# Down projection by seven products of 2 by 2 blocks

## The edit

A step of the down projection becomes 7 products of 4 matmuls. Weight blocks and blocks of `hid` are added first: five weight sums a step and five sums of `hid` for each of 32 pairs of groups, on VectorE. Two sets of four banks take turns. In a step, M3, M4 and M6 are copied out of their banks by ScalarE while M5, M2 and M7 go on adding to these banks; GpSimd adds up the copies into one part of `g_sb`, and VectorE adds the four banks as before. What two parts still lack is put in once, after the last block.

```diff
 def down(t, b, op):
-    for hf in range(2):
-        for x in range(2):
...
-            for kc in range(8):
-                ins = t.matmul(bank[4 + n % 4][:], wt[:, (8 * x + kc) * 128:(8 * x + kc + 1) * 128],
-                               hid[:, kc, hf * 512:(hf + 1) * 512], start=(kc == 0), stop=(kc == 7))
-            ins.then_inc(s_dn, 1)
+    odd, even = hid[:, 1:8:2, :], hid[:, 0:8:2, :]
+    set4 = 4 * (1 - op % 2)
+    for r in down_order(op):   # M3 M4 M6 M1 M5 M2 M7; step 0: M3 M5 M4 M1 M2 M6 M7
+        bk, ws, x = {M1: (0, wsum[0][:, half], hs1[:]), M3: (1, wsum[1][:, half], even[:, :, 0:512]),
+                     M4: (2, wsum[2][:, half], odd[:, :, 512:1024]),
+                     M7: (3, wsum[3][:, half], odd[:, :, 0:512]),
+                     M5: (1, wt[:, 1536:2048], hs5[:]), M2: (2, wt[:, 0:512], hs2[:]),
+                     M6: (3, wsum[4][:, half], even[:, :, 512:1024])}[r]
+        first = r in (M1, M3, M4, M6)
+        if r in (M1, M3, M4, M7, M6):
+            t.wait_ge(s_dws, 5 * n + dws_order(op).index(r) + 1)
...
+        if r in (M5, M2, M7):
+            t.wait_ge(s_dsn, 3 * n + {M5: 1, M2: 2, M7: 3}[r])
...
+        for kc in range(4):
+            if op == 0 and kc == 3:
+                if r in (M3, M4):
+                    t.wait_ge(s_hp, pool_h(j) - (1 if r == M3 else 0))
+                else:
+                    t.wait_ge(s_hs, 5 * j + {M5: HS5, M1: HS1, M2: HS2, M7: HA12, M6: HA21}[r] + 1)
+            ins = t.matmul(bank[set4 + bk][:], ws[:, kc * 128:(kc + 1) * 128], x[:, kc, :],
+                           start=(first and kc == 0), stop=(kc == 3), skip_group_check=True)
+        ins.then_inc(s_dp, 1)
+def down_pool(p, b, op):
...
+    p.tensor_tensor(sn3[:], sn3[:], sn4[:], OP.add).then_inc(s_de, 1)
...
+    p.tensor_tensor(sn3[:], sn3[:], sn6[:], OP.subtract).then_inc(s_de, 1)
+    p.wait_ge(s_acc, 4 * n + 1)
+    p.wait_ge(s_de, 3 * n + 2)
+    p.tensor_tensor(g_part(op, "22"), g_part(op, "22"), sn3[:], OP.add).then_inc(s_de, 1)
...
+def down_scalar(sc, b, op):
...
+    for r, sn, bk in ((M3, sn3, 1), (M4, sn4, 2), (M6, sn6, 3)):
...
+        sc.activation(sn[:], bank[4 * (1 - op % 2) + bk][:], AF.Copy).then_inc(s_dsn, 1)
+def down_wsum(v, b, op, r):                 # b11, b21, b12, b22: 128x512 each
...
+    v.tensor_tensor(wsum[x][:, half], in0, in1, f).then_inc(s_dws, 1)
+def next_wsum(v, b, op, r):
+    if op + 1 < 8:
+        down_wsum(v, b, op + 1, r)
+    elif b + 1 < NBLK:
+        weight_sum(v, 8 * b + 8, (M1, M3, M4, M7, M6).index(r))
+def hid_sums(v, j):                         # 128x512 bf16 each
...
+    v.tensor_tensor(hs5[:, c, :], h11, h12, OP.add).then_inc(s_hs, 1)
+    v.wait_ge(s_hp, pool_h(j))
+    v.tensor_tensor(hs1[:, c, :], h11, h22, OP.add).then_inc(s_hs, 1)
+    v.tensor_tensor(hs2[:, c, :], h21, h22, OP.add).then_inc(s_hs, 1)
+    v.wait_ge(s_hs, 5 * j + 3)
+    v.tensor_tensor(h21, h11, h21, OP.subtract).then_inc(s_hs, 1)
+    v.wait_ge(s_hs, 5 * j + 1)
+    v.tensor_tensor(h12, h12, h22, OP.subtract).then_inc(s_hs, 1)
+def down_vector(v, b, op):
+    next_wsum(v, b, op, M3)
+    next_wsum(v, b, op, M4)
+    for x, bk, r, nxt in (("22", 0, M1, M6), ("12", 1, M5, M1), ("21", 2, M2, None), ("11", 3, M7, M7)):
...
+            v.tensor_tensor(g, g, bank[set4 + bk][:], OP.add).then_inc(s_acc, 1)
+        if nxt is not None:
+            next_wsum(v, b, op, nxt)
+    if b == NBLK - 1 and op >= 1:
+        down_finish(v, op - 1)
 def group_vector(v, i, r):
+    if r == M4 and not up and i % 8:
+        hid_sums(v, j - 1)
```

More of the change, by code:

```diff
@@ L80, in at @@
             return nc.alloc_sbuf_tensor_at(name, shape, dt, offset=base + off)
-        O_XN, O_RING, O_CONST, O_S, O_T = 0, 36864, 61440, 69632, 94208
-        O_SNAP, O_G, O_H, O_GSB, O_X = 104448, 110592, 118784, 135168, 200704
+        O_XN, O_RING, O_CONST, O_S, O_T = 0, 36864, 61440, 69120, 93696
+        O_SNAP, O_G, O_H, O_GSB, O_X = 103936, 110080, 118272, 134656, 200192
         xn = at("xn", O_XN, [128, 16, EXT], BF16)
@@ L109, in build_program2 @@
         hid = at("hid", O_H, [128, 8, TOK], BF16)
+        hs1 = at("hs1", O_X, [128, 4, 512], BF16)
+        hs2 = at("hs2", O_X + 8192, [128, 4, 512], BF16)
+        hs5 = at("hs5", c0 + 2688, [128, 4, 512], BF16)
         g_sb = at("g_sb", O_GSB, [128, 16, TOK], F32)
@@ L113, in build_program2 @@
         st_q = [at(f"st_q{i}", O_G + 2048 * i, [128, TOK], BF16) for i in range(2)]
-        st_k = [at("st_k0", O_G + 4096, [128, EXT], BF16), at("st_k1", O_X + 9088, [128, EXT], BF16)]
+        st_k = [at("st_k0", O_G + 4096, [128, EXT], BF16), at("st_k1", O_X + 8192, [128, EXT], BF16)]
         ck_t = at("ck_t", O_H, [128, EXT], F32)
@@ L128, in build_program2 @@
         p_t = [at(f"p_t{i}", o_att + 58496 + 1024 * i, [128, 4, 128], BF16) for i in range(6)]
-        o_buf = [at(f"o_buf{i}", O_X + 4992 + 2048 * i, [128, TOK], BF16) for i in range(2)]
+        o_buf = [at(f"o_buf{i}", O_X + 4096 + 2048 * i, [128, TOK], BF16) for i in range(2)]
         u_at = [O_S, O_S + 8192, o_att + 44160, o_att + 52352]
@@ L190, in build_program2 @@
         s_hp = sem("hid_by_pool")
-        s_dn = sem("down_done")
+        s_hs = sem("hid_sums_done")
+        s_dws = sem("down_wsums_done")
+        s_dp = sem("down_product_done")
+        s_dsn = sem("down_snap_done")
+        s_de = sem("down_summed_by_pool")
         s_acc = sem("down_added")
+        s_gs = sem("down_shared_added")
+        s_fin = sem("down_finished")
         s_osb = sem("o_loaded")
@@ L250, in build_program2, with down_order, dws_order, ws_order @@
                 names[i, e] = n_dv
+        def down_order(op):
+            return (M3, M5, M4, M1, M2, M6, M7) if op == 0 else (M3, M4, M6, M1, M5, M2, M7)
+        def dws_order(op):
+            return (M3, M4, M1, M7, M6) if op == 0 else (M3, M4, M6, M1, M7)
+        def ws_order(i):
+            return (M3, M4, M6, M1, M7) if i >= 8 and i % 8 == 0 else (M1, M3, M4, M7, M6)
+        def dp_n(b, op, r):
+            return 7 * (8 * b + op) + down_order(op).index(r) + 1
+        DONE = 7 * 8
+        HS5, HS1, HS2, HA21, HA12 = range(5)
+        def g_part(op, x):
+            return g_sb[:, 2 * op + (x in ("12", "22")), (512 if x in ("21", "22") else 0):][:, 0:512]
         def act_n(j, x):
@@ L260, in pool_g, with down_snaps @@
             return pool_h(j - 1) + (1 if x == "11" else 2)
+        def down_snaps(op):
+            return (gate[2], gate[0], gate[1]) if op % 2 else (snap1, snap3, snap4)
         def load_u(s, i):
@@ L402, in load_w @@
                 b, op = (o - W_FFN) // 24, (o - W_FFN) % 24 - 16
-                p.wait_ge(s_dn, 32 * b + 4 * (op + 1))
+                p.wait_ge(s_dp, dp_n(b, op, M2))
+                p.wait_ge(s_dws, 5 * (8 * b + op + 1))
             elif o >= W_FFN:
@@ L465, in group_pool @@
                     if j % 4 == 0 and j >= 4:
-                        p.wait_ge(s_dn, 32 * (j // 4))
+                        p.wait_ge(s_dp, DONE * (j // 4))
                     if j == 0:
@@ L475, in group_pool @@
                 load_w(p, w_group(i) + 1 + NRING)
+        def down_pool(p, b, op):
+            n = 8 * b + op
+            sn6, sn3, sn4 = down_snaps(op)
+            p.wait_ge(s_dsn, 3 * n + 2)
+            p.tensor_tensor(sn3[:], sn3[:], sn4[:], OP.add).then_inc(s_de, 1)
+            p.wait_ge(s_dsn, 3 * n + 3)
+            p.wait_ge(s_de, 3 * n + 1)
+            p.tensor_tensor(sn3[:], sn3[:], sn6[:], OP.subtract).then_inc(s_de, 1)
+            p.wait_ge(s_acc, 4 * n + 1)
+            p.wait_ge(s_de, 3 * n + 2)
+            p.tensor_tensor(g_part(op, "22"), g_part(op, "22"), sn3[:], OP.add).then_inc(s_de, 1)
+            if b == NBLK - 1:
+                p.wait_ge(s_acc, 4 * n + 4)
+                p.wait_ge(s_de, 3 * n + 3)
+                p.tensor_tensor(g_part(op, "11"), g_part(op, "11"), g_part(op, "22"), OP.add).then_inc(s_gs, 1)
         def run_gpsimd(p):
@@ L537, in run_gpsimd @@
                 for op in range(8):
+                    down_pool(p, b, op)
                     if w_down(b, op) + NRING < W_ALL:
@@ L629, in product @@
             first = r in (M1, M3, M4, M6)
[L630 to L633, removed]
+            if r in (M1, M3, M4, M7, M6):
+                t.wait_ge(s_ws, 5 * i + ws_order(i).index(r) + 1)
             if i == 0:
@@ L637, in product @@
                 t.wait_ge(s_vev, NV * NQUAD - {M1: 3, M3: 2, M4: 1}.get(r, 0))
+            elif i % 8 == 0:
+                if first:
+                    t.wait_ge(s_acc, 4 * (i - 1) + {M1: 1, M3: 2, M4: 3, M6: 4}[r])
             elif r == M1:
@@ L656, in down @@
         def down(t, b, op):
-            w = w_down(b, op)
+            n, w, j = 8 * b + op, w_down(b, op), 4 * b + 3
             t.wait_ge(s_w[w % NRING], 16 * (w // NRING + 1))
             wt = ring[w % NRING]
-            j = 4 * b + 3
-            for hf in range(2):
-                for x in range(2):
[L663 to L671, removed]
```

(121 more changed lines are left out.)

## The computation

```python
xn = _layernorm(x)                               # x: (2, 4096, 2048)
s = _L0_attn_ref(xn, Wqkv, bqkv, Wo, bo, sinks)  # attention in a window, 32 heads of 64
gate_up = jnp.einsum('bsh,oh->bso', xn, w_gate_up)   # w_gate_up: (16384, 2048)
gate, up = jnp.split(gate_up, 2, axis=-1)
h = jax.nn.silu(gate) * up                       # 8192 wide
out = jnp.einsum('bsi,hi->bsh', h, w_down)       # w_down: (2048, 8192)
return x + s * jax.nn.silu(out)
```

## The kernel as it stood

| | |
|---|---|
| time, median of 3 runs | 1864.3 us (1858.26 to 1871.08) |
| profiled execution: its time, span of the slowest core | 1862.54 us, 1861.0 us |
| TensorE matmul (PE) busy | 1776.9 us, 95% |
| VectorE (DVE) busy | 992.5 us, 53% |
| GpSimd (POOL) busy | 639.8 us, 34% |
| ScalarE (ACT) busy | 424.7 us, 23% |
| chain of work that ended last, by engine | PE 71%, SP's queue 10%, DMA 7%, POOL 4%, DVE 3% |

### Its profile

How to read it: one execution, slowest core, us unless ns; L and a number is a source line. 1 busy time by engine, 2 the same in 40 slices (tenths; PEclk the granted TensorE clock), 3 DMA queues, 4 the chain that set the end, 5 groups by cost and what they waited for, 6 DMA issues and landing times.

```text
span 1861.0 us, 30192 instructions; the slowest of 8 cores (1841.2 to 1861.0 us)
## 1 busy us (share of the span) xinstructions
PE 1776.9 (95%) x9488; PEld 905.4 (49%) x9488; DVE 992.5 (53%) x1620; ACT 424.7 (23%) x1147; POOL 639.8 (34%) x816
## 2 busy tenths in 40 slices
PE   4799999999889999999999999999999999999999
PEld 2555666666644444444444444444444444444444
DVE  5545656655877446446545535544544554554344
ACT  2113444444454112102202201210210220122100
POOL 2244555555565214304403412421430341342000
PEclk8899999999999999999999999999999999999999
DMA  9398999999955444444444454454454454448694
GB/s 207 105 138 126 133 139 145 149 137 143 142 104 97 90 80 84 87 79 80 85 86 77 84 90 72 88 91 70 90 91 80 80 91 80 80 91 183 131 235 153
DMA packets 177226, 204.29 MB, mean 110 GB/s; under 512 B 128288, under 2 KB 131616, under 8 KB 175920
## 3 DMA queue, kind: packets, MB, share of 16 engines
q0 software_dynamic: 37328, 134.53, 43.2%
q1 hardware_dynamic: 139744, 67.83, 19.8%
HBM read 293.31 MB, written 12.58 MB: 164 GB/s over the span
## 4 chain that ended last, share of the span: by engine, by line
PE 71%; SPq 10%; DMA 7%; POOL 4%; issue 4%; DVE 3%; ACT 1%; DVEq 0%; ACTq 0%; POOLq 0%
PE bank L652 35%; PE bank L673 24%; PE bank L688 6%; SPq L322 5%; PE bank L576 4%; SPq L279 2%; DMA u_buf<-u_ext 2%; DMA p_t<-p_bf 2%; DMA k_f<-st_k 2%; PE bank L569 1%; POOL snap L455 1%; POOL snap L453 1%; DMA q_bd<-st_q 1%; SPq L290 1%; POOL st_q L429 1%
## 5 line engine op out<-in xcount | busy, mean ns | idle before, releaser
L652 PE MATMUL bank<-xn,ws 128*128 128x512 bf16 x2048 | 465.7, 380 | 7.3 <-ACT snap L998 4.0
L673 PE MATMUL bank<-hid,ring 128*128 128x512 bf16 x2048 | 443.3, 379 | 3.9 <-POOL hid L469 3.9
L812 DVE TENSOR_TENSOR ws<-ring 128x1024 bf16<-128x1024 bf16 x320 | 256.6, 808 | 159.2 <-PE bank L652 157.7
L652 PEld LDWEIGHTS bank<-xn,ws 128*128 128x128 bf16 x2048 | 199.8, 98 | 248.3 <-issue 11.3
L673 PEld LDWEIGHTS bank<-hid,ring 128*128 128x128 bf16 x2048 | 199.8, 98 | 247.4 <-issue 7.6
L998 ACT ACTIVATE snap<-bank 128x512 f32<-128x512 f32 x192 | 113.8, 597 | 763.1 <-PE bank L652 561.8
L925 DVE TENSOR_TENSOR g_sb<-g_sb,bank 128x512 f32<-128x512 f32 x224 | 154.0, 687 | 223.8 <-PE bank L673 223.8
L576 PE MATMUL bank<-xn,ring 128*128 128x384 bf16 (+1 forms) x1280 | 258.6, 359 | 5.7 <-ACT xn L952 5.7
L652 PE MATMUL bank<-xs,ring 128*128 128x512 bf16 x1024 | 231.9, 379 | 2.4 <-ACT snap L998 2.4
L576 PEld LDWEIGHTS bank<-xn,ring 128*128 128x128 bf16 x1280 | 125.4, 100 | 114.0 <-issue 21.3
L453 POOL TENSOR_TENSOR snap<-snap,snap 128x512 f32<-128x512 f32 x64 | 81.3, 1271 | 286.1 <-ACT snap L998 286.1
(11 more groups left out here) (82 smaller groups left out, 1444.7 us busy)
## 6 DMA issues: line engine op xcount, KB each, us to landing
ring<-wgu_pack POOLq DMA_DIRECT2D x128, 512.0 KB, 6.7
ring<-wd_pack POOLq DMA_DIRECT2D x64, 512.0 KB, 7.0
ring<-wqkv_pack POOLq DMA_DIRECT2D x48, 512.0 KB, 9.0
u_buf<-u_ext SPq DMA_DIRECT2D x9, 1024.0 KB, 15.2
x_buf<-x_feat SPq DMA_DIRECT2D x16, 512.0 KB, 8.7
ring<-wo_pack POOLq DMA_DIRECT2D x16, 512.0 KB, 8.2
out<-r_buf SPq DMA_DIRECT2D x32, 256.0 KB, 6.1
k_f<-st_k SPq DMA_DIRECT2D x32, 144.0 KB, 10.0
```

Source lines behind the costliest of these rows:

```text
L652: ins = t.matmul(bank[bk][:], wt[:, kc * 128:(kc + 1) * 128], x[:, kc, :], start=(first and kc == 0), stop=(kc == 7), skip_group_check=True)
L673: ins = t.matmul(bank[4 + n % 4][:], wt[:, (8 * x + kc) * 128:(8 * x + kc + 1) * 128], hid[:, kc, hf * 512:(hf + 1) * 512], start=(kc == 0 ...
L812: v.tensor_tensor(wsum[x][:], in0, in1, op).then_inc(s_ws, 1)
```

## Timing with the edit

Run time went up by 1.8%.

The time rose from 1863.18 us (median of 4 runs) to 1898.8 us (median of 4); the ratio is 1.0176, with a 95% interval of 1.0125 to 1.0227. The ratio leaves disturbed runs out on both sides and so isn't the quotient of the medians. The profiled execution took 1898.1 us, with a span of 1896.6 us.

A forecast was written before the change was run, and what follows sets the result against it. The prediction took TensorE to bound the kernel. Products -55 us, VectorE's hold-ups +13, sums of the last hidden tile +12 and the tail +3 gave -27 us: 1838 us, range 1803 to 1872.

The forecast's parts named there:

- The products' saving: Down projection: 4 of 32 matmuls fewer in each of 64 steps, 0.86 us a step, 55 us in all.
- VectorE held up by GpSimd: Down projection steps: two of five block sums held up, 0.3 to 1.3 us together; steps about 6.25 us, 13 us lost.
- The start of a block: First down products wait for sums of the last hidden tile: about 1.5 us each, 12 us for 8 blocks.
- The tail: End of the down projection: two more passes cost about 3 us.
- Hidden sums within the slack of the gate and up groups: Gate and up groups: the other hidden sums fit into their slack, with no time added to the forecast.
- The strongest way to the other side: Down steps: block sums lose 1.28 us twice, VectorE needs 7.2 us, kernel near 1895 us; slower by over 1% had 0.17.

## Review

### Why the prediction was wrong

The prediction was 1838 us, faster; measured was a ratio of 1.0176, about 33 us slower. The main cause: GpSimd's three sums a step hold up VectorE's block sums (0.744 us on average, 0.41 alone), VectorE ends a block up to 2.9 us late, and TensorE pays where a down stage (the eight steps of a block) ends. With these sums cut to 2 columns, most of the addition left out, the kernel ran at 0.9925 of the time before, and the part from the first gate product on became 52 us shorter than with the change in full. Nearly all of the rest of the loss is the first step of each block (28 us) and the first gate and up stage (6 us), which stayed as long with the sums cut. The measured account from the first gate product on, on one core, is -55.6 us for the products and +91 us of losses; forecast were -55 and +28.

- **The products' saving: right.** It was forecast as 0.86 us a step; the middle steps took 6.04 us in place of 6.91, 0.87 less.
- **VectorE held up by GpSimd, 13 us given back in steps of 6.25 us: right mechanism, wrong size and place.** The prediction put VectorE's work at 4.6 us a step, counted two of five sums held up for 0.3 to 1.3 us together, and spread 0.2 us over every step. By its own figures that didn't follow: 4.6 and 1.3 are 5.9 us, which fits into a step of 6.05. In fact half of the sums were held up (162 of 320 took 0.41 us, the others 0.5 to 1.9). In most middle steps the five took 4.1 us in place of 2.1, and VectorE needed 6.1 to 7.2 us a step, 6.5 on average in a typical block. Two sets of banks hid that, and no middle step of the first seven blocks was longer than 6.04 us. The lateness came due at once: up to 3.49 us of idle time before the next gate product, and then in most cases a start at the granted clock of 0.50, the 1.2 GHz level. That cost about 24 us at the ends of seven down stages and 12 us in the gate stages behind them. With only VectorE's order in the last step changed, GpSimd's sums in full, the ratio fell to 1.0009. The steps that failed were the size of the hold-up, which kept VectorE inside the step, and to weigh the average step and not to ask where a lateness is paid.
- **The start of a block, 12 us: mis-sized, it took 28** (8 first steps of about 9.5 us in place of 6.04). The prediction priced the sums of the last hidden tile, but not the copies out of PSUM: two products stood right behind the product whose bank had to be copied first, at 1.11 us of idle time each. Putting another product between the second pair took the first step from 9.48 to 8.21 us.
- **The tail, in which passes put in what two parts of `g_sb` still lack, 3 us: mis-sized, it took about 21** (a last down stage of 71.3 us less the 48.3 of undisturbed steps and 3.45 of its start, and 1.7 behind it). The prediction counted two more passes at the end. They stand in every step of the last block, both inputs in SBUF, beside four GpSimd sums, and took 3.58 us for two where the shortest single one took 0.68. With three of the four sums cut to 2 columns the last block's steps were 6.04 us. Moved beside the output projection, the same passes let the last down stage fall from 71 to 53 us, ratio 1.0084.
- **Hidden sums within the slack of the gate and up groups: wrong in the first stage**, which became 6.1 us longer. The third and fifth group, in which these sums stand beside the softmax passes, took 18.28 us each in place of 15.14 and 15.15. On core 3 TensorE waited 3.38 us behind the fifth group for a VectorE pass; why that pass was late was not tested, so this cause stays open.
- **The strongest way to the other side,** block sums that lose so much that VectorE needs 7.2 us a step, came nearest with its 1895 us. That is luck in part: VectorE needed about 6.5 us, less than the old step of 6.91, and it was not the steps that became longer but the ends of the stages.

The change itself isn't a loss: with VectorE's order in a block's last step, the products' order in its first step and the place of the tail's passes all changed, and no work left out, the kernel ran at 0.9845 (0.9825 to 0.9865) of the time before.

### What to carry to other kernels

Where work moves from TensorE to VectorE and GpSimd, don't price their passes side by side: sort them by where their inputs lie, since here VectorE's passes with both inputs in SBUF waited for GpSimd's sums, and those with one in PSUM did not. Here an engine slower than the step by half a microsecond showed nowhere in the middle of a buffered stage; look at the first and last step of each stage, and put first there what the next stage needs first. When products share an accumulator that must be copied in between, keep another product between the two.

### What the runs showed of the hardware

- A VectorE sum of two SBUF operands of 128x512 in bfloat16 took 0.41 us alone and mostly 0.9 or 1.5 us when a GpSimd sum of 1.27 us ran; float32 sums of two SBUF operands suffered in the same way (1.62 us on average against 0.68 at best). VectorE's sums of one SBUF and one PSUM operand stayed at 0.68 us.
- The wait goes both ways: a GpSimd sum of 1.27 us took 1.52 us when a VectorE sum of two SBUF operands was running at its start.
- An idle time of 3.49 us on TensorE between two dense stages was followed by matmuls of 128x512 at 0.43 us start to start in place of 0.216, and such groups took 13.43 to 14.84 us in place of 12.09 on core 7. On six cores 39 of 42 waits of 2.5 to 3.5 us were followed by it in the changed kernel, and 28 of 42 with another order in the first step. Behind waits of 0.40 and 0.50 us the gate stages had their length of before.
